# Warm-up matmuls, a 256-column split of the last tile, and another sharing of the norm work, in an eight-core RG-LRU block

### What is the reference?

```python
# per sequence x [2048, 1024]; both directions have their own weights
xg  = gelu(x)
u   = xg @ Wx + bx
gx  = sigmoid(u @ Wgx + bgx);  ga = sigmoid(u @ Wga + bga)
a   = ga * sigmoid(a_logit);   v  = sqrt(1 - a*a) * gx * u
h   = scan(h = a*h + v)              # forwards, and backwards for the other direction
y   = (h_f @ Wo_f + bo_f + h_b @ Wo_b + bo_b) / 2 + x
r1  = x + (gelu(y) @ ld_W + ld_b + x)
x1  = layernorm(r1)
f   = clip((x1 @ sign(W_ffn).T) * scale + bias, -100, 100)
out = layernorm(x1 + f)
```

### What does the change do?

It does six things:

- x comes in another layout from HBM, so that a piece is 4 KB in one run for each partition instead of two of 2 KB; the first four pieces are issued from two queues; tile 1 is issued after the sixth slab of Wxf, not the fourth, and tile 2 without a wait for the eighth.
- TensorE runs 40 matmuls on zeros at the start; ScalarE runs one small gelu there.
- The last tile of 512 columns of `u5` becomes two of 256, and `u6(12)`, `u6(13)`, `u7(11)`, `u7(12)` are put among the eight `u5` of the second.
- The bias addition after `scaled` moves from GpSimd to VectorE. The clip is split: ScalarE takes relu(f+100), VectorE min(.., 200) in the sum with x1; every element is then 100 higher, which the mean takes off.
- GpSimd's addition of `ld_b` waits for the `x1` two blocks before.
- The last two output norms are done by VectorE and not by ScalarE.

```diff
+        return x_hbm.ap()[:, t * 4096 + kk * 1024: t * 4096 + (kk + 1) * 1024]
...
+    def cols(t):
+        return (512 * t, 512) if t < 3 else (1536 + 256 * (t - 3), 256)
+
+    def tile_of(j):
+        return (j // 4, j % 4) if j < 12 else (3 + (j - 12) // 2, j % 2)
...
+        e.wait_ge(s_warm, 1)
+        for i in range(40):
+            e.matmul(bank(7), a3[:, 0:128], a3[:, 0:512], start=True, stop=True)
...
             for k in ks:
                 c = 8192 * d + o * 1024 + k * 128
-                mm = e.matmul(ps, a4[:, c:c + 128],
-                              hv[:, k * 2048 + t * 512: k * 2048 + (t + 1) * 512],
+                mm = e.matmul(ps[:, 0:w], a4[:, c:c + 128],
+                              hv[:, k * 2048 + c0: k * 2048 + c0 + w],
                               start=d == 0 and k == 0, stop=d == 1 and k == CH - 1)
...
-        u6(12)
-        u7(11)
-        u6(13)
+        for i in range(2):
+            u5(32 + 4 * i)
+            u5(33 + 4 * i)
+            u6(12 + i)
+            u5(34 + 4 * i)
+            u5(35 + 4 * i)
+            u7(11 + i)
+
         u6(14)
-        u7(12)
         u6(15)
         u7(13)
         u7(14)
...
-        def r2(i):
-
-            e.wait_ge(s_fb, i + 1)
-            e.tensor_scalar(f_ap[i % 4], f_ap[i % 4], 100.0, -100.0,
-                            ALU.min, ALU.max).then_inc(s_cl, 1)
+        def biased(i):
+            e.wait_ge(s_sc, i + 1)
+            e.tensor_add(f_ap[i % 4], f_ap[i % 4], fbi).then_inc(s_fb, 1)
+
+        def summed(i):
+
+
             e.wait_ge(s_cl, i + 1)
             e.wait_ge(s_x1, i + 1)
-            e.scalar_tensor_tensor(f_ap[i % 4], f_ap[i % 4], 1.0, x1v(i),
-                                   ALU.mult, ALU.add, accum_out=st("sum2", i)).then_inc(s_r2, 1)
+            e.scalar_tensor_tensor(f_ap[i % 4], f_ap[i % 4], 200.0, x1v(i),
+                                   ALU.min, ALU.add, accum_out=st("sum2", i)).then_inc(s_r2, 1)
...
+        def norm2d(i):
+            e.wait_ge(s_rs2, i + 1)
+            e.tensor_scalar(f_ap[i % 4], f_ap[i % 4], st("nm2", i), st("rs2", i),
+                            ALU.add, ALU.mult).then_inc(s_od, 1)
...
+        for i in range(2):
+            y(32 + 4 * i)
+            biased(10 + i)
+            y(33 + 4 * i)
+            r1(12 + i)
+            summed(10 + i)
+            y(34 + 4 * i)
+            y(35 + 4 * i)
+            x1(12 + i)
+            scaled(11 + i)
+
...
+        e.wait_ge(s_warm, 1)
+        e.activation(x1v(2)[:, 0:8], a3[:, 0:8], AF.Gelu_apprx_tanh).then_inc(s_pre, 1)
...
+        def lower(i):
+
+            e.wait_ge(s_fb, i + 1)
+            e.activation(f_ap[i % 4], f_ap[i % 4], AF.Relu, bias=c100_sb.ap()).then_inc(s_cl, 1)
...
             if t == 1:
-                e.wait_ge(d_wx[3], 16)
-            if t == 2:
-                e.wait_ge(d_wx[7], 16)
+                e.wait_ge(d_wx[5], 16)
...
+            if j >= 4:
+
+                e.wait_ge(s_x1, j - 1)
             e.tensor_tensor(r1_ap[j % 4], r1_ap[j % 4], ldbh, ALU.add).then_inc(s_xa, 1)
...
-        def bias_row(i):
-            e.wait_ge(s_sc, i + 1)
-            e.tensor_tensor(f_ap[i % 4], f_ap[i % 4], fbi, ALU.add).then_inc(s_fb, 1)
```

More of the change, by code:

```diff
@@ L25, in build_program @@
     nc = bass.Bass("TRN2", target_bir_lowering=False)
-    x_hbm = nc.dram_tensor("x", [D, S], F32, kind="ExternalInput")
+    x_hbm = nc.dram_tensor("x", [128, CH * S], F32, kind="ExternalInput")
     xn_hbm = nc.dram_tensor("xn", [S, D], F32, kind="ExternalInput")
@@ L43, in build_program @@
     mhalf_sb = nc.alloc_sbuf_tensor("mhalf_sb", [128, 1], F32)
+    c100_sb = nc.alloc_sbuf_tensor("c100_sb", [128, 1], F32)
     stat_sb = nc.alloc_sbuf_tensor("stat_sb", [128, 11 * NJ], F32)
@@ L78, in x_piece @@
     def x_piece(t, kk):
-        return x_hbm.ap()[kk * 256:(kk + 1) * 256, t * 512:(t + 1) * 512].rearrange(
-            "(c p) s -> p c s", c=2)
+        return x_hbm.ap()[:, t * 4096 + kk * 1024: t * 4096 + (kk + 1) * 1024]
     gx_ap = [f32v(0, 2048), f32v(24576, 2048)]
@@ L106, in g2 @@
         return a3[:, 8192 + (t % 2) * 4096: 8192 + (t % 2 + 1) * 4096]
+    def cols(t):
+        return (512 * t, 512) if t < 3 else (1536 + 256 * (t - 3), 256)
+    def tile_of(j):
+        return (j // 4, j % 4) if j < 12 else (3 + (j - 12) // 2, j % 2)
     def x1v(j):
+        if j == NJ - 1:
+            return bfv(16384, 1024)
         return bfv([45056, 47104, 77824][j % 3], 1024)
@@ L119, in b6 @@
     def b6(j):
-        return 0 if j == 14 else 4
+        return 0 if j == 15 else 4
     def b7(i):
-        return 0 if i == 14 else 6
+        return 2 if i == 14 else 4 if i == 15 else 6
     sem = nc.alloc_semaphore
@@ L137, in build_program @@
     d_out = [sem(f"d_out{i}") for i in range(4)]
+    s_warm = sem("s_warm")
     s_const = sem("s_const")
     s_pconst = sem("s_pconst")
+    s_pre = sem("s_pre")
     s_ae = sem("s_ae")
@@ L180, in build_program @@
     s_o = sem("s_o")
+    s_od = sem("s_od")
     def pe_program(e):
+        e.wait_ge(s_warm, 1)
+        for i in range(40):
+            e.matmul(bank(7), a3[:, 0:128], a3[:, 0:512], start=True, stop=True)
         for t in range(NT):
@@ L243, in half5 @@
             hv = a1 if d == 0 else a2
+            c0, w = cols(t)
             for k in ks:
                 c = 8192 * d + o * 1024 + k * 128
-                mm = e.matmul(ps, a4[:, c:c + 128],
-                              hv[:, k * 2048 + t * 512: k * 2048 + (t + 1) * 512],
+                mm = e.matmul(ps[:, 0:w], a4[:, c:c + 128],
+                              hv[:, k * 2048 + c0: k * 2048 + c0 + w],
                               start=d == 0 and k == 0, stop=d == 1 and k == CH - 1)
@@ L275, in u6 @@
         def u6(j):
-            t, jj = divmod(j, 4)
+            t, jj = tile_of(j)
+            w = cols(t)[1]
             if j == 0:
@@ L280, in u6 @@
                 e.wait_ge(d_wld, 128)
-            else:
-                e.wait_ge(s_r1, min(j, 14))
+            elif j < 15:
+                e.wait_ge(s_r1, j)
             if jj == 0:
@@ L286, in u6 @@
                 for c in range(2):
-                    mm = e.matmul(bank(b6(j) + c), g2(t)[:, k * 512 + jj * 128: k * 512 + (jj + 1) * 128],
+                    mm = e.matmul(bank(b6(j) + c), g2(t)[:, k * w + jj * 128: k * w + (jj + 1) * 128],
                                   wld[:, k * 1024 + c * 512: k * 1024 + (c + 1) * 512],
@@ L296, in u7 @@
                 e.wait_ge(s_sgn, 8)
-            elif i == 14:
+            elif i < 14:
+                e.wait_ge(s_sc, i)
+            elif i == 15:
                 e.wait_ge(s_r1, 15)
-            else:
-                e.wait_ge(s_sc, min(i, 14))
             e.wait_ge(d_xt[i % 4], 16 * (i // 4 + 1))
@@ L344, in dve_program @@
     def dve_program(e):
+        e.memset(a3[:, 0:512], 0.0).then_inc(s_warm, 1)
         e.memset(mhalf_sb.ap(), -0.5).then_inc(s_const, 1)
+        e.memset(c100_sb.ap(), 100.0).then_inc(s_const, 1)
         e.wait_ge(d_vec, 16)
         e.tensor_add(dvec_sb[:, 16:24], vcols("bof"), vcols("bob")).then_inc(s_const, 1)
-        e.wait_ge(s_const, 2)
+        e.wait_ge(s_const, 3)
         e.tensor_scalar_mul(dvec_sb[:, 16:24], dvec_sb[:, 16:24], 0.5).then_inc(s_const, 1)
@@ L402, in y @@
             ps = bank(u) if u < 8 else bank((u - 8) % 3)
-            e.scalar_tensor_tensor(u_ap[u % 2], ps, 0.5, xd_ap(u),
+            w = cols(u // CH)[1]
+            e.scalar_tensor_tensor(u_ap[u % 2][:, 0:w], ps[:, 0:w], 0.5, xd_ap(u)[:, 0:w],
                                    ALU.mult, ALU.add).then_inc(s_y, 1)
@@ L465, in dve_program @@
         scaled(0)
[L466 to L477, removed]
+        for i in range(2):
+            y(12 + 2 * i)
+            biased(i)
+            r1(2 + i)
+            summed(i)
+            y(13 + 2 * i)
+            x1(2 + i)
+            scaled(1 + i)
         for i in range(8):
             y(16 + 2 * i)
-            r2(2 + i)
+            biased(2 + i)
             r1(4 + i)
+            summed(2 + i)
             y(17 + 2 * i)
@@ L485, in dve_program @@
             scaled(3 + i)
[L487 to L493, removed]
+        for i in range(2):
+            y(32 + 4 * i)
[7 more added lines that the diff above has]
+            scaled(11 + i)
         r1(14)
-        scaled(12)
+        biased(12)
+        r1(15)
         x1(14)
-        r2(12)
-        r1(15)
+        summed(12)
+        x1(15)
         scaled(13)
-        x1(15)
-        r2(13)
+        biased(13)
+        summed(13)
         scaled(14)
-        r2(14)
+        biased(14)
         scaled(15)
-        r2(15)
+        biased(15)
+        summed(14)
+        summed(15)
+        norm2d(14)
+        norm2d(15)
     def act_program(e):
+        e.dma_start(xs_ap(0, 1), x_piece(0, 1)).then_inc(d_x[1], 16)
+        e.dma_start(xs_ap(0, 3), x_piece(0, 3)).then_inc(d_x[3], 16)
         e.dma_start(vecs_sb.ap(), vecs_hbm.ap()).then_inc(d_vec, 16)
+        e.wait_ge(s_warm, 1)
```

(82 more changed lines are left out.)

### What did one profiled run look like?

The page is one execution under the profiler, slowest core; times in us unless marked ns, Lnnn a source line. Parts: engine busy times, 40 slices in busy tenths (PEclk is TensorE's granted clock), DMA queues, the critical chain, the costliest instruction groups (busy, mean ns, idle before and its releaser), DMA issues.

```text
span 611.3 us, 7051 instructions; the slowest of 8 cores (606.1 to 611.3 us)
## 1 busy us (share of the span) xinstructions
PE 563.5 (92%) x2560; PEld 251.2 (41%) x2560; DVE 330.5 (54%) x284; ACT 281.9 (46%) x236; POOL 142.3 (23%) x189
## 2 busy tenths in 40 slices
PE   1869999999999999999999999999999999997950
PEld 0324444444444444444444444444444444443410
DVE  0314420000777667777777668465666566666851
ACT  2053012224677777767767773323333434333332
POOL 1107020000120000001000000335444445446542
PEclk9979999999999999999999999999999999999975
DMA  7999995001393223222332037944445454435321
GB/s 173 141 287 251 165 161 98 1 0 19 37 166 57 34 37 48 37 34 35 39 49 35 0 81 244 312 117 105 107 123 135 121 121 120 105 96 163 103 87 69
DMA packets 42306, 62.89 MB, mean 103 GB/s; under 512 B 19616, under 2 KB 19616, under 8 KB 42144
## 3 DMA queue, kind: packets, MB, share of 16 engines
q1 hardware_dynamic: 31760, 43.52, 25.6%
q0 software_dynamic: 10368, 18.88, 21.3%
q10 hardware_dynamic: 144, 0.04, 0.1%
HBM read 68.72 MB, written 8.39 MB: 126 GB/s over the span
## 4 chain that ended last, share of the span: by engine, by line
PE 83%; DMA 5%; DVE 4%; POOL 2%; issue 2%; ACT 2%; SPq 1%; DVEq 0%; POOLq 0%; ACTq 0%
PE psB L205 23%; PE psA L205 23%; PE psA L246 16%; PE psB L287 7%; PE psB L304 6%; DMA A<-x 4%; PE psA L196 4%; PE psB L196 3%; PE psB L246 2%; DVE A L418 2%; POOL A L789 1%; DVE A L436 1%; DMA A<-Wxf 1%; DVE A L410 1%; POOL stat_sb L776 1%
## 5 line engine op out<-in xcount | busy, mean ns | idle before, releaser
L205 PE MATMUL psA<-A 128*128 128x512 bf16 x640 | 141.4, 379 | 0.0
L205 PE MATMUL psB<-A 128*128 128x512 bf16 x640 | 141.4, 379 | 0.0
L246 PE MATMUL psA<-A 128*128 128x512 bf16 x448 | 100.8, 379 | 0.0
L205 PEld LDWEIGHTS psA<-A 128*128 128x128 bf16 x640 | 62.7, 98 | 75.4
L205 PEld LDWEIGHTS psB<-A 128*128 128x128 bf16 x640 | 62.6, 98 | 75.6
L375 DVE TENSOR_TENSOR A<-A 128x2048 f32<-128x2048 f32 x16 | 36.7, 2292 | 53.6 <-ACT A L543 53.6
L246 PEld LDWEIGHTS psA<-A 128*128 128x128 bf16 x448 | 43.8, 98 | 52.8
L304 PE MATMUL psB<-A 128*128 128x512 bf16 x240 | 57.0, 392 | 5.7 <-DMA A<-A 5.7
L553 ACT ACTIVATE A<-A,dvec_sb 128x512 bf16<-128x512 f32 x32 | 23.0, 721 | 78.2 <-DVE A L403 78.1
L370 DVE TENSOR_SCALAR A<-A,dvec_sb 128x2048 f32<-128x2048 f32 x16 | 20.6, 1285 | 71.1 <-ACT A L536 69.7
L287 PE MATMUL psB<-A 128*128 128x512 bf16 x240 | 54.2, 379 | 0.8 <-DVE A L410 0.8
(11 more groups left out here) (63 smaller groups left out, 506.6 us busy)
## 6 DMA issues: line engine op xcount, KB each, us to landing
A<-x SPq DMA_DIRECT2D x16, 512.0 KB, 11.1
A<-x SPq DMA_DIRECT2D x32, 256.0 KB, 4.4
A<-xn SPq DMA_DIRECT2D x16, 512.0 KB, 5.2
out<-A SPq DMA_DIRECT2D x16, 512.0 KB, 5.2
A<-Wffn SPq DMA_DIRECT2D x8, 512.0 KB, 9.6
A<-Wxf POOLq DMA_DIRECT2D x8, 256.0 KB, 8.1
A<-Wxb POOLq DMA_DIRECT2D x8, 256.0 KB, 18.1
A<-Wgxf POOLq DMA_DIRECT2D x8, 256.0 KB, 4.0
```

Source lines behind the costliest of these rows:

```text
L205: last = e.matmul(ps[:, t * 512:(t + 1) * 512], wt[:, k * 128:(k + 1) * 128], mv[:, k * 2048 + t * 512: k * 2048 + (t + 1) * 512], start=k ...
L246: mm = e.matmul(ps, a4[:, c:c + 128], hv[:, k * 2048 + t * 512: k * 2048 + (t + 1) * 512], start=d == 0 and k == 0, stop=d == 1 and k == C ...
```

### What were the times without the change?

| | |
|---|---|
| time, median of 3 | 613.44 us (613.15 to 613.52) |
| profiled execution: its own time | 613.54 us |
| its span, slowest core (others from 606.1) | 611.3 us |
| TensorE matmul busy | 563.5 us (92%) x2560 |
| VectorE busy | 330.5 us (54%) |
| ScalarE busy | 281.9 us (46%) |
| GpSimd busy | 142.3 us (23%) |
| one 128x128 by 128x512 matmul in the records, gate product | 379 ns (overlapping; a row of 8 follows at 1.73 us) |
| one `x1` (L418, 128x1024 to bf16, x16) | 2678 ns mean |
| one GpSimd bias addition (L789, x16) | 2374 ns mean |
| one `dma_start_transpose`, issue to landing | 3.1 us median |
| mean granted TensorE clock of the slowest core | 0.975 of full |

### Did it help?

New time over old: 0.9765, so faster.

The changed kernel takes 599.0 us (median; 598.4 to 599.46), against 613.48 us for the kernel before on the same chip. The ratio is 0.9765, 95% interval 0.9748 to 0.9782: 14.5 us faster.

What follows compares the result with a forecast made beforehand. TensorE was taken to bound the middle, with the change acting at both ends. The terms 3 + 12.5 - 1.5 + 2.5, some 16.5 to 18 us of 613.4, gave 596 us, range 589 to 603.

Steps and rivals of the forecast that it cites:

- Where time is lost before: Tail: ten `u6` and `u7` blocks after the last output-projection block need 34.6 us, and TensorE stalls 15 us more.
- The step that failed: Tail: narrow tiles let four blocks run among projection blocks, leaving 2 to 3 us of stall, 12.5 us won.
- The term for the norms: After the last sign block: added ScalarE pass, no GpSimd addition or queued older work; 16.5 to about 14 us, 2.5 won.
- `x1` no longer meets GpSimd: Steady part: `x1` and GpSimd no longer meet, given with VectorE's small added load as reason for no loss.
- VectorE's own load: Steady part: VectorE busy 99.34 of 160 us; bias addition in, clip out adds under half a microsecond a block.
- The head: Start: 4 KB runs, two queues and earlier x bring the second tile's last pairs forward by about 3 us.
- The price of 256 columns: Tail: 256 matmuls become 512 of half width, costing about 1.5 us.
- The total: Whole kernel: some 16.5 to 18 us of 613.4 saved, predicted 596 us.

### Why the forecast held in its total and not in its cause

The kernel went from 613.48 to 599.0 us, and the main cause is the new sharing and order of the norm work on VectorE, GpSimd and ScalarE. With it alone undone the kernel took 610.85 us against 597.83, 13.0 us more, where the kernel before took 612.97. In these numbers and all those of parts below, plain DMA copies stand for the DMA transposes. It is not the narrow tiles: with the last tile kept at 512 columns the kernel took 598.65 us, the same within 1.6 us of noise. That the total came out near is luck. The forecast booked 12.5 us to the narrow tiles and 2.5 to the norms, and the runs show nearly the reverse: nothing clear of the noise for the one, 13.0 us for the other.

- **Where time is lost before**: the place was right and the owner was wrong. The forecast saw 15 us of TensorE's stall behind the last projection block, and the trace before has them: 10.4 us of waits and 4.4 us in blocks at the lower clock. (Its own sum, 544.98 and 34.6, gives 579.6 us and not 579.4, which changes nothing.) But the chain that ended last leaves TensorE at 544.8 us for good and runs over VectorE, ScalarE and GpSimd to the end. The last wait of 5.7 us and the slow block behind it lie off that chain. The 16.5 us that the forecast counted behind the last matmul are for the same reason no chain that starts from it.
- **The step that failed**: "with narrow tiles four of these blocks run among projection blocks: 12.5 us won". It took the stalls for a lack of independent matmuls. With narrow tiles, the new head and the old sharing of the norms TensorE's last block did end at 585.2 us and not 594.6, but the work behind it grew from 16.6 to 23.7 us. The last blocks left one by one, 7.49 us each, against TensorE's 3.46. The reason is a ring of lists that are worked off in order: GpSimd adds the bias of a block only after the inverse deviation of the block before, and that needs the clip, sum and square of that block on VectorE and ScalarE. Filling TensorE's gaps does not help when the engines behind it are the slower ones. With the new sharing the gaps nearly closed without filling: TensorE waits 2.8 us in the tail with the wide tile.
- **The term for the norms**: 2.5 us was forecast, for what follows the last matmul alone, and that went from 16.5 to 14.9 us. Undoing the whole sharing cost 13.0 us. It has three parts. Moving the bias addition off GpSimd, alone, gave 4.6 us (612.97 to 608.37). Holding GpSimd's `ld_b` addition until `x1` is done gave 3.2 us when it was added to that (to 605.19), and the kernel with the wide tile lost 3.5 us when the hold was undone and the addition put beside `x1` (598.65 to 602.17). The rest, some 4 to 5 us by difference (605.19 less what the head gives, to 598.65), is the order and what goes with it: `r1` and its square ahead of the older block's sum, the split clip, the last two norms on VectorE. No run took these apart. The trace shows the order at work: in the old order `r1(15)` waited from 569.9 to 573.91 us behind block 12's bias, clip and sum, and the last sign block waited 4.95 us for its input; in the new one it started as its matmuls ended.
- **"`x1` no longer meets GpSimd"** stood in the forecast as a reason for no loss. It was a gain: `x1` lies between `u6` and the transfer that `u7` waits for, and its mean fell from 2678 to 1036 ns. It takes 0.81 us alone and 2.7 beside a GpSimd addition. The Trainium skill, GPSIMD Engine Reference, section 1 (Specifications), says that the two engines share their SBUF interfaces and contend for VectorE instructions in a two-port mode or with two SBUF inputs. The traces agree for the sum with x1, which has two SBUF inputs (1.22 us alone, 3.10 beside an addition); `x1` has one, and no trace shows in which mode it runs.
- **VectorE's own load**: the forecast had under 0.5 us more in a block for the bias addition in place of the clip. The addition took 1.43 us in the mean and the clip 0.69, so it was 0.74.
- **The head**: 3 us forecast. The traces show 1.2 us, and undoing it cost 2.0 to 2.3 us with 0.5 to 3.5 allowed by the noise, so that 3 is not excluded. It did not come in the way forecast: the gelu that releases the second tile's last pairs started at 37.73 us after 37.84, so x arrived no earlier there. The rest of the 1.2 us is that the same 26 matmuls behind it took 7.26 us and not 8.41, at a mean granted clock of 0.79 and not 0.68. The warm matmuls were not tried alone.
- **The price of 256 columns**: 1.5 us forecast, and no row stood behind it. The tile has 128 matmuls that become 256, not 256 that become 512. A pair of narrow blocks takes 3.49 us, a wide block 3.46, so the eight pairs cost about 0.3 us.
- **The total**: 599.0 us against a forecast of 596. By the traces the head gave 1.8 us less than forecast and the work behind the last matmul 0.9 us less, and what TensorE still loses, 2.67 us of wait and 1.7 in a slow block, was 4.4 us where 2 to 3 were forecast. The cheap narrow tiles gave 1.2 us back.

### What carries over to other kernels?

When a bottleneck engine stalls near the end, follow the chain that ended last before giving that engine more to do: here the chain before left TensorE 66 us ahead of the end. Then look for a ring of in-order lists behind it. Equal distances between one helper's instructions (7.49 us here against 3.46 us of matmuls) point to one. Opening it is not enough by itself: with the same instructions only reordered in the last three blocks the kernel gained 2.7 us, since VectorE's sum then met a GpSimd addition and took 3.10 us in place of 1.22. Put the instruction that releases the bottleneck engine ahead of older blocks' finishing work, and start a GpSimd addition when VectorE reads PSUM, not when it works in SBUF. Of two parts made for the same gap, undo each alone: here the time was the same with and without the narrow tiles, and 13.0 us longer without the new sharing.

### What did the runs show of the hardware?

- A GpSimd addition of 128x1024 float32 slows VectorE more than itself: `x1` goes from 0.81 to 2.7 us, the sum with x1 from 1.22 to 3.10 us. GpSimd's own addition goes from 2.35 to 2.65 us beside that sum, and 2.80 is the longest that the trace before has.
- An instruction of VectorE that reads PSUM is not slowed: `scaled` at 560.15 us took 1.22 us while GpSimd's addition ran from 559.17 us on, in the changed kernel with copies.
- GpSimd's one-element instructions are slowed too. Beside VectorE's bias addition, clip and sum the three of an inverse deviation took 1.13, 1.01 and 0.90 us; alone they take 0.19, 0.55 and 0.19. In the kernel with the bias alone moved, GpSimd's timeline has:

```profile
587.31 1.13 POOL L775 TENSOR_SCALAR stat_sb<-stat_sb 128x1 f32<-128x1 f32 x1 [6.08 <-ACT A L567]
588.59 1.01 POOL L778 TENSOR_TENSOR stat_sb<-stat_sb,mhalf_sb 128x1 f32<-128x1 f32 x1
589.74 0.90 POOL L787 TENSOR_TENSOR stat_sb<-stat_sb 128x1 f32<-128x1 f32 x1
```

- Moving the 16 bias additions to VectorE is no saving for VectorE by itself: moved alone, they raised its busy time from 330.6 to 344.5 us. With the `ld_b` addition held as well it was 325.3 us, since the collisions with `x1` were gone.
